# Softmax denominators of an attention kernel: three wide VectorE adds per unit in the place of four narrow ones on VectorE and two on GpSimd

### What is the reference?

```python
scores = jnp.einsum('bhqd,bhkd->bhqk', Qr, Kr) / HEAD_DIM ** 0.5   # Qr, Kr: rotated q and k
weights = jax.nn.softmax(scores, axis=-1)
out = jnp.einsum('bhqk,bhkd->bhqd', weights, V_rep)
...
x = _layernorm(x + out @ W_o)
x = _layernorm(x + gelu(x @ W0.T + bias0) @ W1.T + bias1)
```

### What was edited?

P becomes four buffers of two steps each, so that an add takes 2,048 columns. VectorE makes three adds per unit: P0 + P1 and then P2 into `accD` in fp32, then P3 into `sumD` in bf16. GpSimd adds nothing any more and keeps its DMA issues, which wait for less. The normalisation of the unit before goes between the first two adds, where it stood behind the third; the matmuls with ones all read `sumD` and go one step earlier, as do the Ln and the Exp on ScalarE.

```diff
--- before.py
+++ after.py
@@ -75,10 +75,9 @@
     xo = at("xo", [128, DC, Q], BF16, 32)
     wks = at("wks", [128, DC, GW], BF16, 64)
     wvs = at("wvs", [128, DC, GW], BF16, 80)
-    P = [at(f"P{i}", [128, 2 * B], BF16, 64 + 2 * i) for i in range(8)]
-    accD, accP = at("accD", [128, 2 * B], F32, 80), at("accP", [128, 2 * B], F32, 84)
-    sumD = [at(f"sumD{i}", [128, 2 * B], BF16, 88 + 2 * i) for i in range(2)]
-    sumP = [at(f"sumP{i}", [128, 2 * B], BF16, 92 + 2 * i) for i in range(2)]
+    P = [at(f"P{i}", [128, 4 * B], BF16, 64 + 4 * i) for i in range(4)]
+    accD = at("accD", [128, 4 * B], F32, 80)
+    sumD = [at(f"sumD{i}", [128, 4 * B], BF16, 88 + 4 * i) for i in range(2)]
     kv = at("kv", [128, G, 2, S], BF16, 96)
     wqs = [at(f"wqs{i}", [128, DC, 128], BF16, 128 + 4 * i) for i in range(3)]
     ct, st_ = at("ct", [128, S], BF16, 140), at("st", [128, S], BF16, 144)
@@ -122,13 +121,17 @@
     v_mm, v_cp, k_mm = sem("v_mm"), sem("v_cp"), sem("k_mm")
     r_cp, rope = sem("r_cp"), sem("rope")
     q_mm, st_mm, expd, av_mm = sem("q_mm"), sem("st_mm"), sem("expd"), sem("av_mm")
-    dadd, padd = sem("dadd"), sem("padd")
+    dadd = sem("dadd")
     den_mm, lnd_s, rden_s, norm = sem("den_mm"), sem("lnd_s"), sem("rden_s"), sem("norm")
     wo_mm, r_add, ln_st, ln_mv = sem("wo_mm"), sem("r_add"), sem("ln_st"), sem("ln_mv")
     a_ln, a_rstd, ln_nm, x_bf = sem("a_ln"), sem("a_rstd"), sem("ln_nm"), sem("x_bf")
     x_tr, x1ev, r1n, b1a = sem("x_tr"), sem("x1ev"), sem("r1n"), sem("b1a")
     f1_mm, gelu, f2_mm, f2_add = sem("f1_mm"), sem("gelu"), sem("f2_mm"), sem("f2_add")
     o_dve, o_act = sem("o_dve"), sem("o_act")
+
+    def p_tile(t, k, n):
+        o = (2 * (t % 2) + k) * B
+        return P[t // 2][:, o:o + n * B]
 
     def kvh(u):
         return (u // 2) % G
@@ -206,12 +209,10 @@
         def den(u):
             e.wait_ge(r_cp, min(16 + u + 3, 16 + NU))
             o = bank(6 + u % 2)
-            e.wait_ge(dadd, 4 * u + 4)
-            T.matmul(o, ones.ap(), sumD[u % 2][:, 0:B], start=True, stop=False)
-            T.matmul(o, ones.ap(), sumD[u % 2][:, B:2 * B], start=False, stop=False)
-            e.wait_ge(padd, 2 * u + 2)
-            T.matmul(o, ones.ap(), sumP[u % 2][:, 0:B], start=False, stop=False)
-            T.matmul(o, ones.ap(), sumP[u % 2][:, B:2 * B], start=False, stop=True).then_inc(den_mm, 1)
+            e.wait_ge(dadd, 3 * u + 3)
+            for k in range(4):
+                mm = T.matmul(o, ones.ap(), sumD[u % 2][:, k * B:(k + 1) * B], start=k == 0, stop=k == 3)
+            mm.then_inc(den_mm, 1)
 
         e.wait_ge(consts, 2)
         qk(0)
@@ -225,7 +226,7 @@
                 if t == 0 and u >= 2:
                     e.wait_ge(norm, u - 1)
                 for k in range(2):
-                    mm = T.matmul(bank(4 + u % 2), vv(kvh(u), 2 * t + k), P[t][:, k * B:(k + 1) * B],
+                    mm = T.matmul(bank(4 + u % 2), vv(kvh(u), 2 * t + k), p_tile(t, k, 1),
                                   start=t == 0 and k == 0, stop=t == 7 and k == 1)
                 mm.then_inc(av_mm, 1)
                 if u + 2 < NU:
@@ -235,7 +236,7 @@
                         if u >= 2:
                             e.wait_ge(lnd_s, u - 1)
                     q_proj(u + 2, 2 * t, 2 * t + 2)
-                if u and t == 3:
+                if u and t == 2:
                     den(u - 1)
 
         def wo_tile(j):
@@ -331,14 +332,11 @@
                 e.wait_ge(st_mm, i + 1)
                 if u:
                     e.wait_ge(av_mm, i - 7)
-                    if t in (1, 3, 5):
-                        e.wait_ge(padd, 2 * (u - 1) + 1 + t // 5)
-                    else:
-                        e.wait_ge(dadd, 4 * (u - 1) + {0: 1, 2: 1, 4: 2, 6: 3, 7: 4}[t])
-                SC.activation(P[t].ap(), PT[t % 2].ap(), AF.Exp, scale=SCALE).then_inc(expd, 1)
+                    e.wait_ge(dadd, 3 * (u - 1) + max(t // 2, 1))
+                SC.activation(p_tile(t, 0, 2), PT[t % 2].ap(), AF.Exp, scale=SCALE).then_inc(expd, 1)
+                if u and t == 4:
+                    den_ln(e, u - 1)
                 if u and t == 5:
-                    den_ln(e, u - 1)
-                if u and t == 6:
                     den_exp(e, u - 1)
         den_ln(e, NU - 1)
         den_exp(e, NU - 1)
@@ -444,10 +442,10 @@
         def add(u, n, a, b, need):
             e.wait_ge(expd, need)
             if u or n:
-                e.wait_ge(dadd, 4 * u + n)
-            if n == 3 and u >= 2:
+                e.wait_ge(dadd, 3 * u + n)
+            if n == 2 and u >= 2:
                 e.wait_ge(den_mm, u - 1)
-            DV.tensor_add(sumD[u % 2].ap() if n == 3 else accD.ap(), a, b).then_inc(dadd, 1)
+            DV.tensor_add(sumD[u % 2].ap() if n == 2 else accD.ap(), a, b).then_inc(dadd, 1)
 
         def normalise(u):
             e.wait_ge(rden_s, u + 1)
@@ -458,15 +456,14 @@
         rope_q(0)
         for u in range(NU):
             if u:
-                add(u - 1, 3, accD.ap(), P[7].ap(), 8 * u)
+                add(u - 1, 2, accD.ap(), P[3].ap(), 8 * u)
             if u + 1 < NU:
                 rope_q(u + 1)
-            add(u, 0, P[0].ap(), P[2].ap(), 8 * u + 3)
-            add(u, 1, accD.ap(), P[4].ap(), 8 * u + 5)
-            add(u, 2, accD.ap(), P[6].ap(), 8 * u + 7)
+            add(u, 0, P[0].ap(), P[1].ap(), 8 * u + 4)
             if u:
                 normalise(u - 1)
-        add(NU - 1, 3, accD.ap(), P[7].ap(), 8 * NU)
+            add(u, 1, accD.ap(), P[2].ap(), 8 * u + 6)
+        add(NU - 1, 2, accD.ap(), P[3].ap(), 8 * NU)
         normalise(NU - 1)
 
         def stats(k, t, col):
@@ -530,17 +527,7 @@
         for h in range(3):
             GP.dma_start(out=wqs[h].ap(), in_=wq[h]).then_inc(d_wq[h], 16)
         for u in range(NU):
-            e.wait_ge(expd, 8 * u + 4)
-            if u:
-                e.wait_ge(padd, 2 * u)
-            if u + 1 < NU:
-                e.wait_ge(rope, 4 * (16 + u + 2))
-            GP.tensor_add(accP.ap(), P[1].ap(), P[3].ap()).then_inc(padd, 1)
-            e.wait_ge(expd, 8 * u + 6)
-            e.wait_ge(padd, 2 * u + 1)
-            if u >= 2:
-                e.wait_ge(den_mm, u - 1)
-            GP.tensor_add(sumP[u % 2].ap(), accP.ap(), P[5].ap()).then_inc(padd, 1)
+            e.wait_ge(expd, 8 * u + 1)
             h = u // 2
             if u % 2 == 0 and h + 3 < H:
                 e.wait_ge(q_mm, u + 2)
@@ -585,8 +572,7 @@
             if 1 <= t < 5:
                 e.wait_ge(av_mm, 8 * (24 + 2 * t))
             if t == 5:
-                e.wait_ge(dadd, 4 * NU)
-                e.wait_ge(padd, 2 * NU)
+                e.wait_ge(dadd, 3 * NU)
             SY.dma_start(out=r[t].ap(), in_=xn[t * 128:(t + 1) * 128, :]).then_inc(d_r[t], 16)
         e.wait_ge(wo_mm, 2 * NT)
         SY.dma_start(out=b1b.ap(), in_=b1f.partition_broadcast(128)).then_inc(d_b1, 16)
```

### What did one profiled run look like?

The page is one execution under the profiler, slowest core; times in us unless marked ns, Lnnn a source line. Parts: engine busy times, 40 slices in busy tenths (PEclk is TensorE's granted clock), DMA queues, the critical chain, the costliest instruction groups (busy, mean ns, idle before and its releaser), DMA issues.

```text
span 1534.9 us, 18529 instructions; the slowest of 8 cores (1531.2 to 1534.9 us)
## 1 busy us (share of the span) xinstructions
PE 1484.8 (97%) x6912; PEld 668.3 (44%) x6912; DVE 627.7 (41%) x658; ACT 427.5 (28%) x475; POOL 338.3 (22%) x283
## 2 busy tenths in 40 slices
PE   5799999999999899999999999999999999999997
PEld 2344444444444345544444444444444444444443
DVE  0244899999999635403103103103013013022057
ACT  0011787787777404620010010010110100100122
POOL 7000565555554500370100100100100100001000
PEclk9999999999999999999999999999999999999999
DMA  9960235101111790364480570660850940921513
GB/s 141 164 94 15 55 56 79 32 15 28 29 42 32 177 176 2 70 104 74 64 143 13 83 137 1 105 115 1 124 95 1 146 74 2 167 51 23 87 65 155
DMA packets 42389, 116.59 MB, mean 76 GB/s; under 512 B 4032, under 2 KB 16320, under 8 KB 41152
## 3 DMA queue, kind: packets, MB, share of 16 engines
q0 software_dynamic: 38128, 96.48, 39.6%
q1 hardware_dynamic: 4176, 18.94, 3.5%
HBM read 203.49 MB, written 8.39 MB: 138 GB/s over the span
## 4 chain that ended last, share of the span: by engine, by line
PE 81%; issue 7%; DVE 4%; ACT 4%; DMA 2%; POOL 1%; ACTq 0%; DVEq 0%; POOLq 0%
PE ps L318 26%; PE ps L302 25%; PE ps L254 7%; PE ps L228 4%; PE ps L187 4%; PE ps L289 4%; PE ps L202 3%; PE ps L144 3%; PE ps L148 3%; DMA wks<-wk 2%; ACT P L338 2%; DVE att L455 1%; DVE r L507 1%; DVE stt L474 1%; ACT lnd L395 1%
## 5 line engine op out<-in xcount | busy, mean ns | idle before, releaser
L318 PE MATMUL ps<-w1s,dg 128*128 128x512 bf16 x2048 | 444.3, 379 | 1.5 <-DVE r L507 1.2
L507 DVE TENSOR_TENSOR r<-r,ps 128x1024 f32<-128x1024 f32 x128 | 156.1, 1220 | 692.9 <-PE ps L318 692.9
L302 PE MATMUL ps<-x1T,w0s 128*128 128x512 bf16 x1792 | 387.9, 379 | 0.0
L318 PEld LDWEIGHTS ps<-w1s,dg 128*128 128x128 bf16 x2048 | 199.9, 98 | 244.6 <-issue 4.3
L338 ACT ACTIVATE P<-ps 128x1024 bf16<-128x1024 f32 x256 | 261.2, 1023 | 78.6 <-PE ps L202 71.5
L302 PEld LDWEIGHTS ps<-x1T,w0s 128*128 128x128 bf16 x1792 | 175.3, 98 | 211.4
L384 ACT ACTIVATE dg<-ps,b0fm 128x1024 bf16<-128x1024 f32 x56 | 62.4, 1114 | 711.6 <-PE ps L302 711.6
L450 DVE TENSOR_TENSOR accD<-accD,P 128x1024 f32<-128x1024 f32 x64 | 186.6, 2916 | 10.2 <-ACT P L338 4.0
L228 PE MATMUL ps<-P,kv 128*128 128x512 bf16 x512 | 152.2, 379 | 8.9 <-DVE att L455 8.0
L538 POOL TENSOR_TENSOR accP<-P,P 128x1024 f32<-128x1024 bf16 x32 | 92.8, 2900 | 278.0 <-ACT P L338 142.8
L202 PE MATMUL ps<-qr,kv 128*128 128x512 bf16 x512 | 152.1, 379 | 1.5 <-ACT P L338 1.3
(11 more groups left out here) (66 smaller groups left out, 826.8 us busy)
## 6 DMA issues: line engine op xcount, KB each, us to landing
w0s<-w POOLq DMA_DIRECT2D x64, 512.0 KB, 14.2
w1s<-w POOLq DMA_DIRECT2D x64, 512.0 KB, 18.4
wqs<-wq POOLq DMA_DIRECT2D x16, 512.0 KB, 5.3
r<-xn SPq DMA_DIRECT2D x8, 1024.0 KB, 8.6
out<-r SPq DMA_DIRECT2D x16, 512.0 KB, 3.0
xo<-xT POOLq DMA_DIRECT2D x8, 512.0 KB, 57.0
woA<-wo POOLq DMA_DIRECT2D x16, 256.0 KB, 5.9
woB<-wo POOLq DMA_DIRECT2D x8, 512.0 KB, 23.4
```

Of the source, the lines that this page charges most:

```text
L302: mm = T.matmul(bank(2 * (c % 2) + hq), w0s[c][:, dc, :], x1T[:, dc, hq * B:(hq + 1) * B], start=dc == 0, stop=dc == DC - 1)
L318: mm = T.matmul(bank(4 + 2 * dh + nb), dg[c][:, t * 128:(t + 1) * 128], w1s[c][:, o:o + B], start=c == 0, stop=c == NCK - 1)
L507: DV.tensor_add(half, half, PT[2 + dh].ap()).then_inc(f2_add, 1)
```

### What were the times without the change?

| | |
|---|---|
| time, median of 3 runs (lowest to highest) | 1537.46 us (1537.22 to 1537.82) |
| the profiled execution: its own time, and the span of its slowest core | 1536.94 us, 1534.9 us |
| spans of the 8 cores | 1531.2 to 1534.9 us |
| busy share of the span: TensorE, VectorE, ScalarE, GpSimd | 97%, 41%, 28%, 22% |
| the same from 300 to 400 us, inside attention: TensorE, VectorE, ScalarE, GpSimd | 98.1, 95.4, 78.4, 50.6 of 100 us |
| granted TensorE clock in every window from 95 to 620 us | 1.00 |
| one exponential (L338), ScalarE | 1.02 us |
| one GpSimd add (L538, L543), mean | 2.90 us, 2.85 us |

### Faster or slower?

Faster: a run takes 0.92% less time than it did.

The kernel after takes 1523.11 us (median of four, 1522.66 to 1523.67) against 1537.46 us for the kernel before (median of three, 1537.22 to 1537.82): 0.9908 of it, 95% interval 0.9895 to 0.9922, about 14.4 us less. The profiled execution after took 1522.66 us, its slowest core 1521.1 us, 13.8 us less than the span before.

What follows compares the result with a forecast made beforehand. The prediction took VectorE to pace attention, with TensorE almost always at work. Removing 28 waits of 0.34 us (9.5 us) and one of 1.4 us saves 10.9 us, giving 1526.5 us, 8 times in 10 between 1522.5 and 1533.0.

Steps and rivals of the forecast that it cites:

- VectorE paces the stage and the 0.34 us that TensorE loses per unit can be won: Attention stage: VectorE needs 11.56 us per unit, TensorE 11.22 without the gap; the 0.34 us gap should go.
- the two long adds are long through GpSimd: VectorE's two accumulating adds per unit, 6.03 us together: excess over 1.21 us each taken for contention with GpSimd's adds.
- The rival named beforehand: VectorE's long adds slow of themselves, 3.0 us per 1,024 columns: 64 us more, 1601 us; chance of slower 0.05.
- an add of 2,048 columns takes about 2.3 us and VectorE's work about 10 us per unit: VectorE in attention: three wide adds 6.9 us, with normalisation and rotation of q about 10 us, under TensorE's 11.2.
- the normalisation, which comes earlier, has time in hand: VectorE's normalisation in each attention unit: comes earlier after the change, with some microseconds in hand.
- The sum, 28 waits of 0.34 us and one of 1.4 us, 10.9 us: TensorE's waits for the normalisation: 28 times 0.34 us is 9.5 us, plus one of 1.4 us, 10.9 in all.
- the longest of the 28 waits, 2.5 us: One of TensorE's 28 waits for the normalisation, listed at 2.5 us but counted at 0.34 us like the others.
- the wait of 1.4 us: One further TensorE wait, ahead of the output projection, claimed to go: 1.4 us.

### Why was the prediction right?

The main cause of the 14.4 us is that GpSimd no longer adds. Its two adds per unit made two of VectorE's last 2.96 us where they take 1.22 alone. VectorE then needed 11.56 us per unit of attention, more than the 11.22 us of TensorE's matmuls, and TensorE waited for the normalisation at the end of VectorE's queue. With GpSimd's two adds alone taken away from the kernel before (three of the eight P are then missing from the denominators), it took 1522.8 to 1523.9 us, the same as with the whole change (1522.7 to 1523.7). With a memset of GpSimd in the place of each add, which writes the same tile and reads nothing, it took 1521.8 to 1522.9.

- *That VectorE paces the stage and the 0.34 us that TensorE loses per unit can be won*: right. Over 28 units the stage went from 324.42 to 314.25 us, and TensorE is busy in all of the latter.
- *That the two long adds are long through GpSimd*, which was assumed because they lay beside its adds: right, and now shown. Without GpSimd's adds, in otherwise the same work of VectorE, they take 1.22 us, with the same fp32 input and output. The rival named beforehand was that adds with fp32 in and out are slow of themselves, with 1601 us. It falls: in the kernel after, such an add of 2,048 columns takes 2.28 us.
- *That an add of 2,048 columns takes about 2.3 us and VectorE's work about 10 us per unit*: right; 2.28 us, and a unit of 11.23 us less 1.1 us in which VectorE waits for the reciprocal is 10.1. What the width is worth was not run by itself. By an estimate from these numbers, the six narrow adds of the kernel before, all on VectorE at 1.22 us each in the place of the three wide ones, make it 10.6 us, still under 11.22: the width would not be what brings the time.
- *That the normalisation, which comes earlier, has time in hand*: true but of no account. With the wide adds kept and the normalisation put back behind the second of them, the kernel took 1522.6 to 1523.2 us. The new order alone (the normalisation between VectorE's first two adds, the matmuls with ones and the reciprocal a step earlier), given to the kernel before with GpSimd's adds kept, brought it to 1529.9 and 1530.7 us. It ended the steady gap, since part of GpSimd's time then falls where VectorE waits or reads PSUM: the two long adds together fell from 6.03 to 4.72 us. But the last two units lost 7.2 us against the kernel after, most of it a wait of TensorE of 4.79 us for one add of VectorE that took 4.49 us.
- *The sum, 28 waits of 0.34 us and one of 1.4 us, 10.9 us*: too small by 2.9 us against the 13.8 us between the two traces. That is most of the 3.4 us by which the measured 1523.1 us lies under the forecast, only 0.6 us inside the lower end of its range. The mis-sized term is the longest of the 28 waits, 2.5 us: the prediction named it and then counted it at 0.34 us. It lies in the last two units, where TensorE has no q projection to fill the time and VectorE's pace counts in full; with the wait of 1.4 us these units gave 3.8 us where the sum had 1.7. The other 27 waits come to 9.2 us, and two units of the kernel before that took 0.36 us longer than the rest, for a reason not looked for, add 0.7: 9.9 us ahead of the last two units, 13.8 in all. Both could be read beforehand, the first in the list of waits from its column of the longest, the second in the timeline.

### What carries over to other kernels?

Work given to GpSimd isn't free for VectorE where both read SBUF: here a GpSimd add of 1,024 columns cost VectorE 1.74 us of a turn lost, while VectorE does the same add itself in 1.22 us. Look for one instruction shape with two durations (1.22 and 2.96 us) and lay the two engines' ends side by side: the list of waits has nothing, the time sits in the instruction. When a steady gap is summed up over units, take the units at the edge, with another mix of work, as a term of their own.

### What was not expected of the hardware?

With GpSimd's adds replaced by memsets, its memset and VectorE's add ran over each other at full pace (0.96 and 1.22 us), where in the kernel before two adds beside each other took 2.97 and 2.96 us.

In the kernel before with nothing but the new order, an add of VectorE that began at 500.49 us ended 1.1 us after an add of GpSimd whose record begins only at 501.73. In the first 1.24 us GpSimd issued DMAs. That alone doesn't lengthen an add: in the kernel before, one of the same shape took 1.22 us in the middle of four such issues. The timelines of its VectorE and GpSimd:

```profile
509.61 1.22 DVE L450 TENSOR_TENSOR sumD<-accD,P 128x1024 bf16<-128x1024 f32 x1
```

```profile
507.95 2.90 POOL L555 DMA_DIRECT2D woB<-wo  x4
```

What held the other add in its first 1.24 us stays open.

TensorE waited 4.79 us for that add, and the wait cost it more than its length: from the matmul behind it to the output projection 6.8 us passed (505.13 to 511.90), in the kernel after 5.6 (499.95 to 505.56). Windows of the kernel with the new order alone, with the granted clock in the third column from the end:

```profile
505.00:507.00 2.00, 1.87 (x5) 0.72 (x6) 1.23 (x1) 0.01 (x1) 0.00 (x0) 0.57 0.95 108
507.00:509.00 2.00, 2.00 (x7) 0.71 (x6) 0.00 (x0) 1.63 (x3) 0.00 (x0) 0.58 1.12 211
509.00:512.00 3.00, 2.56 (x12) 0.91 (x11) 2.34 (x2) 2.32 (x3) 2.76 (x2) 1.00 1.09 193
```

After the pause TensorE was granted its lower level, 1.2 GHz, for most of 4 us (0.50 in every half microsecond from 505.5 to 508.5), with matmuls 0.43 us apart in place of 0.22, and then 2.4 GHz again. In the Trainium skill the page "TensorE: Matmul & The Clock Gate", Part 1, gives these two levels and the lower one for an idle array; this one pause agrees.
